# Attention of a four-stage block: where L is sent, where its diagonal is set, and how two of four solution tiles are turned

## The chip, the cores and the metric

One core of a Trainium2 chip. The metric is the time of one execution on the device, in microseconds (us); the profile adds, for one execution, what each engine did and when. Engines: PE is TensorE (PEld its weight loads), DVE is VectorE, ACT is ScalarE, POOL is GpSimd, SP is SyncE, which here only issues DMAs.

## The reference, cut to what matters

The block is x = x + attn_a(LN(x)); x = x + ffn(LN(x)); x = x + attn_b(LN(x)); x = x + ffn(LN(x)), with x of 32 x 256 x 128 in f32. The change touches attn_a alone, a gated delta rule:

```python
def _L0_attn_a_ref(x, Wq, bq, Wk, bk, Wv, bv, Wa, ba, Wb, bb, Wg, bg, Wo, bo):
    q = x @ Wq + bq
    k = x @ Wk + bk
    v = x @ Wv + bv
    k = k / jnp.maximum(jnp.linalg.norm(k, axis=-1, keepdims=True), 1e-12)
    alpha = jax.nn.sigmoid(x @ Wa + ba)
    beta = jax.nn.sigmoid(x @ Wb + bb)
    gate = jax.nn.sigmoid(x @ Wg + bg)
    def step(S, ins):
        q_t, k_t, v_t, a_t, b_t, g_t = ins
        kkT = k_t[:, :, None] * k_t[:, None, :]
        trans = a_t[:, :, None] * (I - b_t[:, :, None] * kkT)
        vkT = v_t[:, :, None] * k_t[:, None, :]
        S = jnp.einsum('bij,bjk->bik', S, trans) + b_t[:, :, None] * vkT
        o = jnp.einsum('bc,bcd->bd', q_t, S) * g_t
        return (S, o)
    ...
    y = jnp.swapaxes(o, 0, 1) @ Wo + bo
```

## The kernel before, in words

The recurrence over 256 tokens is not stepped. For every batch entry the kernel forms a lower triangular matrix L of products of keys, weighted by beta and the running product of alpha, inverts it in 128 x 128 tiles, and multiplies the values with the inverse. A group is four tiles of 128 tokens, that is two batch entries of two tiles; there are 16 groups. Each engine runs its own program, in order, and engines meet at semaphores (`pool.wait_ge(LT_out, landed(n))` holds GpSimd until a DMA has landed). `attention_half(b, s, i, e, nxt)` is written once for each engine and called 19 times by `in_order`: in half h, group b = h is begun (k, its norm, L), s = h - 1 has its 16 x 16 diagonal leaves solved, i = h - 2 has the leaves' inverses joined to 128 x 128 (levels 4, 5, 6), e = h - 3 is ended (v, the solution, the output), and nxt = h + 1 is normalised. The order of these pieces on each engine is written out by hand.

The pieces that matter here, each with its line:

- VectorE writes LT, the transposed L, from PSUM (L982, `LTraw_done`). GpSimd sets its diagonal to 1 with an affine_select of 128 x 512 (L572, `LT_done`).
- SP sends LT to memory (L473, `LT_out`) and brings the 32 leaves of 16 x 16 back, one leaf a partition (L484, tile leafV, `leaf_in`). Its order within a half is: the solved leaves of the previous group out (L469, tile leafR), LT out (L473), those solved leaves back as the diagonal of R (L479, `R_in`), LT's leaves in (L484).
- GpSimd solves the leaves in 14 steps of two instructions each (L543 the product into leaf_tmp, L547 the subtraction in leafV), chained by `leaf_step`. Between step 3 and step 4 it takes kinv, the inverse norm of k, by a power (L566), for which VectorE sums the squares of k (L1015) and clips the sum (L1017, `kmax_done`). Ahead of the leaf steps stand, in each half, the xb add of the residual and the output's bias (L556) and the rstd of the layer norm (var L523, rstd L526), which waits for VectorE's statistics (mv, L942). VectorE's shift (L949) waits for rstd.
- VectorE makes leafR from leafV (L1062, `leaf_done`), transposes R into T (L1007), and adds v's bias (L1010, `v_done`). v1 (L1022, `v1_done`) subtracts a correction from the second tile of each batch entry, that is tiles 1 and 3 of a group.
- PE multiplies T by L (times_M, L1436) and by R (times_T, L1443) to join the inverse, forms w0 = R v for tiles 0 and 2 (L1462), which ScalarE copies to w0tok, the correction from it (L1485), and then WT, the transposed solution of all four tiles, as products of vtok and Rm (L1497). It transposes with an identity (abc L1476, kT L1507).

In the order of SP's half, the wait that the change edits stands here:

```python
if s is not None:
    n, k = s
    sp.wait_ge(leaf_done, done(n))
    sp.dma_start(dram_leaves(R_dram[k % 2]), leaf_grid(leafR[k % 2][:, :])).then_inc(R_out, 16)
if b is not None:
    n, k = b
    sp.wait_ge(LT_done, done(n))
    sp.dma_start(dram_tiles(LT_dram[k % 2]), tile4(LT[k][:, 0:GROUP])).then_inc(LT_out, 16)
```

Of the kernel before, what the change touches and what calls it, by code (L numbers as in the profile page):

```python
# [14 lines left out]
GROUP_TILES = 4  # L15
# [6 lines left out]
LEAF = 16  # L22
# [48 lines left out]
def build(nc, x_in, Wq, bq, Wk, bk, Wv, bv, Wa, ba, Wb, bb, Wg, bg, Wo, bo,  # L71
# [7 lines left out]
    with ctx:  # L79
# [202 lines left out]
        TILE_LEAF = LEAF * P + LEAF  # L282
        LEAF_STEPS = 2 * (LEAF - 2)

# [122 lines left out]
        def _(sp):  # L407
# [56 lines left out]
            def leaves_half(b, s, i, e, nxt):  # L464
# [5 lines left out]
                if b is not None:  # L470
                    n, k = b
                    sp.wait_ge(LT_done, done(n))
                    sp.dma_start(dram_tiles(LT_dram[k % 2]), tile4(LT[k][:, 0:GROUP])).then_inc(LT_out, 16)  # L473
# [39 lines left out]
        def _(pool):  # L513
# [18 lines left out]
            def leaf_steps(n, k, first, last):  # L532

                V = leaf_grid(leafV[k % 2][:, :])
                for s in range(first, last):
                    below = LEAF - 1 - s
                    prod = leaf_tmp[:, 0:s * below].rearrange("r (c t) -> r c t", t=below)
                    at = LEAF_STEPS * n + 2 * (s - 1)
                    if s == 1:
                        pool.wait_ge(leaf_in, landed(n))  # L540
                    if at > 0:
                        pool.wait_ge(leaf_step, at)
                    nc.gpsimd.tensor_tensor(prod, V[:, s:s + 1, s + 1:LEAF].broadcast_to([leaf_rows, s, below]),  # L543
                                            V[:, 0:s, s:s + 1].broadcast_to([leaf_rows, s, below]),
                                            ALU.mult).then_inc(leaf_step, 1)
                    pool.wait_ge(leaf_step, at + 1)
                    nc.gpsimd.tensor_tensor(V[:, 0:s, s + 1:LEAF], V[:, 0:s, s + 1:LEAF], prod,  # L547
                                            ALU.subtract).then_inc(leaf_step, 1)

            def attention_half(b, s, i, e, nxt):  # L550
# [18 lines left out]
                if b is not None:  # L569
                    n, k = b  # L570
                    pool.wait_ge(LTraw_done, done(n))
                    nc.gpsimd.affine_select(out=tile4(LT[k][:, 0:GROUP]), in_=tile4(LT[k][:, 0:GROUP]),  # L572
                                            compare_op=ALU.not_equal, fill=1.0, base=0,
                                            pattern=[[0, GROUP_TILES], [-1, P]], channel_multiplier=1).then_inc(LT_done, 1)
# [342 lines left out]
        def _(dve):  # L917
# [69 lines left out]
            def attention_half(b, s, i, e, nxt):  # L987
# [15 lines left out]
                if i is not None:  # L1003
# [3 lines left out]
                    nc.vector.transpose(Tm[k % 2], Rm[k % 2]).then_inc(T_done, 1)  # L1007
                    dve.wait_ge(v_mm, done(n))
                    dve.wait_ge(WT_mm, done(n - 2))
                    nc.vector.tensor_tensor(tile4(vtok[k % 2]), tile4(begin_bank[2][:, :]), per_tile(bv_row[:, :]),  # L1010
                                            ALU.add).then_inc(v_done, 1)
                if b is not None:
# [3 lines left out]
                    dve.wait_ge(kss_done, done(n))  # L1016
                    nc.vector.tensor_scalar(kss[k % 2], kss[k % 2], 1e-24, None, ALU.max).then_inc(kmax_done, 1)  # L1017
                if e is not None:
                    n, k = e
# [391 lines left out]
        def _(pe):  # L1411
# [35 lines left out]
            def attention_half(b, s, i, e, nxt):  # L1447
# [44 lines left out]
                if e is not None:  # L1492
                    n, k = e
                    pe.wait_ge(v1_done, done(n))
                    pe.wait_ge(og_done, done(n - 1))
                    for t in range(GROUP_TILES):
                        last = mm(end_bank[2][:, cols(t)], vtok[k % 2][:, cols(t)], Rm[k % 2][:, cols(t)], start=True, stop=True)  # L1497
                    last.then_inc(WT_mm, 1)
# [360 lines left out]
```

## Time and profile before

| | us |
|---|---|
| median of 3 runs | 910.61 (907.99 to 913.01) |
| the profiled execution | 907.54 |
| its span, first to last instruction | 905.7 |
| PE busy in it | 805.3 (89%) |
| DVE busy | 633.0 (70%) |
| ACT busy | 531.3 (59%) |
| POOL busy | 468.5 (52%) |

The profile is of one execution. A row of a timeline gives the start in us from the span's start, the duration, the engine, the line, the operation, the tiles as out<-in with their shapes, the count, and in brackets how long the engine sat idle before it and what ended that. The granted clock of PE is 0.954 of full speed over the span.

### The profile page before, as it was taken

The page shows a single profiled execution, that of the slowest core. Times are in us where ns is not written, and L with a number is a line of the kernel's source. Part 1 is how long each engine was busy: PE and PEld are TensorE (multiplying, and loading weights), DVE is VectorE, ACT ScalarE, POOL GpSimd, SP SyncE. Part 2 cuts the span into 40 slices and gives each one's busy share as a digit, 9 for nine tenths or more (in the row PEclk, how much of TensorE's full clock was granted, in tenths as well). Part 3 has the DMA queues.
Part 4 walks back from the last instruction along what each step waited for, and adds up shares of the span by engine and source line. Part 5 has one row for each costly group of instructions (what it writes and reads, how often), then busy time and mean ns, then how long its engine had stood idle before and what let it go on. Part 6 is the DMA issues. An engine that isn't in the chain of part 4 may idle for free.

```text
span 905.7 us, 16757 instructions
## 1 busy us (share of the span) xinstructions
PE 805.3 (89%) x5274; PEld 589.0 (65%) x5274; DVE 633.0 (70%) x1758; ACT 531.3 (59%) x1037; POOL 468.5 (52%) x803
## 2 busy tenths in 40 slices
PE   1369999999999886999748899999999999879997
PEld 1258888888888674777634465655655555547776
DVE  1357787877787536777665778888878766547775
ACT  2225434443443335777445778888887878647775
POOL 0366666666667501222132489769769866832221
PEclk9979999999999899999856999999999999969999
DMA  7411111111211100000000000000000000001111
GB/s 214 104 28 48 33 27 37 44 28 28 54 27 28 30 11 1 1 0 0 1 1 7 0 2 8 1 1 1 8 1 2 8 1 1 1 1 47 46 45 49
DMA packets 57734, 22.02 MB, mean 24 GB/s; under 512 B 20960, under 2 KB 57312, under 8 KB 57664
## 3 DMA queue, kind: packets, MB, share of 16 engines
q1 hardware_dynamic: 57664, 21.13, 9.2%
q8 instruction: 38, 0.62, 0.3%
q14 instruction: 32, 0.26, 0.1%
HBM read 11.49 MB, written 9.63 MB: 23 GB/s over the span
## 4 chain that ended last, share of the span: by engine, by line
PE 59%; POOL 12%; issue 11%; DVE 7%; DMA 6%; ACT 2%; SPq 0%; POOLq 0%; ACTq 0%; DVEq 0%
PE bank L1619 10%; PE bank L1681 6%; PE bank L1598 4%; PE bank L1599 4%; PE bank L1708 4%; POOL leafV L547 4%; POOL leaf_tmp L543 4%; PE bank L1800 3%; PE bank L1685 3%; PE bank L1722 3%; PE bank L1695 3%; PE bank L1694 2%; DMA ff<-R_dram 2%; PE bank L1716 2%; PE bank L1779 2%
## 5 line engine op out<-in xcount | busy, mean ns | idle before, releaser
L1306 DVE SCALAR_TENSOR_TENSOR arena<-bank,convw_sb,arena 128x510 f32<-128x510 f32 (+2 forms) x192 | 142.6, 745 | 37.7 <-ACT arena L824 32.9
L523 POOL TENSOR_TENSOR var_eps<-mv,eps_cols 128x4 f32<-128x4 f32 x66 | 14.0, 212 | 277.9 <-DVE mv L928 164.9
L600 POOL TENSOR_TENSOR arena<-arena 128x768 f32<-128x768 f32 x64 | 114.9, 1815 | 12.9 <-ACT arena L851 12.9
L1619 PEld LDWEIGHTS bank<-downT,ff 128*128 128x128 f32 x768 | 89.5, 192 | 8.5 <-DVE ff L1127 6.2
L1619 PE MATMUL bank<-downT,ff 128*128 128x128 f32 x768 | 91.3, 275 | 2.1 <-DVE ff L1127 2.1
L793 ACT ACTIVATE ff<-bank 128x512 f32<-128x512 f32 x96 | 56.8, 592 | 57.0 <-PE bank L1599 57.0
L706 ACT ACTIVATE xn<-x_all,shift,rstd 128x128 f32<-128x128 f32 x136 | 55.6, 480 | 36.3 <-DVE shift L949 36.3
L1681 PE MATMUL bank<-xnT,win_sb 128*128 128x512 f32 x128 | 72.5, 651 | 3.1 <-DVE arena L1306 3.1
L713 ACT ACTIVATE ff<-bank 128x256 f32<-128x256 f32 (+2 forms) x80 | 34.0, 424 | 66.8 <-PE bank L1443 37.7
L845 ACT ACTIVATE arena<-bank 128x384 f32<-128x384 f32 x128 | 60.0, 490 | 22.1 <-PE bank L1697 21.8
L543 POOL TENSOR_TENSOR leaf_tmp<-leafV 32x14 f32<-32x14 f32 (+6 forms) x224 | 55.8, 249 | 32.8 <-DMA leafV<-LT_dram 17.7
L547 POOL TENSOR_TENSOR leafV<-leafV,leaf_tmp 32x14 f32<-32x14 f32 (+6 forms) x224 | 62.3, 278 | 17.6
L526 POOL TENSOR_TENSOR rstd<-var_eps,half_neg 128x4 f32<-128x4 f32 x66 | 67.4, 1021 | 5.6 <-ACT xn L706 0.6
L1127 DVE SCALAR_TENSOR_TENSOR ff<-bank,ff 128x512 f32<-128x512 f32 x96 | 64.3, 687 | 2.1 <-ACT ff L793 0.7
L689 ACT ACTIVATE xnT<-bank 128x512 f32<-128x512 f32 x34 | 20.2, 596 | 76.6 <-PE bank L1430 76.6
L982 DVE SCALAR_TENSOR_TENSOR arena<-bank,arena 128x256 f32<-128x256 f32 (+1 forms) x128 | 44.6, 410 | 25.4 <-PE bank L1515 16.7
L606 POOL TENSOR_TENSOR arena<-arena 128x512 f32<-128x512 f32 x32 | 40.2, 1270 | 38.5 <-DVE arena L1313 38.3
L824 ACT ACTIVATE arena<-bank,convb_sb,convw_sb 128x512 f32<-128x512 f32 x64 | 49.8, 778 | 12.0 <-PE bank L1681 12.0
L696 ACT ACTIVATE xn<-x_all,shift,rstd 128x128 f32 (+1 forms) x128 | 52.4, 482 | 0.1
L1708 PE MATMUL bank<-arena 128*64 128x256 f32 (+1 forms) x512 | 48.4, 332 | 1.7 <-DVE x_all L1178 1.2
L1430 PE MATMUL bank<-tab,xn 128*128 128x128 f32 x136 | 24.9, 314 | 26.8 <-issue 15.6
L1708 PEld LDWEIGHTS bank<-arena 128*64 128x64 f32 x512 | 31.8, 136 | 24.3 <-issue 13.7
(191 smaller groups left out, 2041.0 us busy)
## 6 DMA issues: line engine op xcount, KB each, us to landing
LT_dram<-arena SPq DMA_DIRECT2D x16, 256.0 KB, 2.4
ff<-R_dram SPq DMA_DIRECT2D x16, 256.0 KB, 2.9
out<-x_all SPq DMA_DIRECT2D x8, 512.0 KB, 3.2
x_all<-in_L_attn_a_x SPq DMA_DIRECT2D x7, 512.0 KB, 7.1
tab<-in_tables SPq DMA_DIRECT2D x1, 513.0 KB, 5.3
x_all<-in_L_attn_a_x SPq DMA_DIRECT2D x2, 256.0 KB, 3.1
R_dram<-tab SPq DMA_DIRECT2D x2, 256.0 KB, 2.7
leafV<-LT_dram SPq DMA_DIRECT2D x16, 32.0 KB, 2.7
```

Source lines behind the costliest of these rows:

```text
L526: nc.gpsimd.tensor_tensor(rstd[u][:, :], var_eps[u][:, :], half_neg[:, :], ALU.pow).then_inc(rstd_done, 1)
L543: nc.gpsimd.tensor_tensor(prod, V[:, s:s + 1, s + 1:LEAF].broadcast_to([leaf_rows, s, below]), V[:, 0:s, s:s + 1].broadcast_to([leaf_rows, ...
L547: nc.gpsimd.tensor_tensor(V[:, 0:s, s + 1:LEAF], V[:, 0:s, s + 1:LEAF], prod, ALU.subtract).then_inc(leaf_step, 1)
L600: nc.gpsimd.tensor_tensor(score[h], cb[g % 2], hgam[h], ALU.mult).then_inc(score_done, 1)
L706: last = nc.scalar.activation(xn[u][:, cols(t)], x_all[:, n % GROUPS * GROUP + t * P:n % GROUPS * GROUP + (t + 1) * P], ACT.Identity, scal ...
L793: nc.scalar.activation(silu_g[u][:, j, :], bank[u][(1, 3, 1)[j]][:, :], ACT.Silu, scale=DEQUANT).then_inc(silu_done[u], 1)
L845: nc.scalar.activation(hgam[h][:, batch * TRI:(batch + 1) * TRI], step_bank[batch][:, 0:TRI], ACT.Exp).then_inc(hgam_done, 1)
L1127: nc.vector.scalar_tensor_tensor(hidT[u][:, j, :], bank[u][(2, 0, 2)[j]][:, :], DEQUANT, silu_g[u][:, j, :], ALU.mult, ALU.mult).then_inc( ...
L1306: nc.vector.scalar_tensor_tensor(acc_of[:, :, s:SEQ], src_of[:, :, 0:SEQ - s], convw_sb[:, r, TAPS - 1 - s:TAPS - s], acc_of[:, :, s:SEQ], ...
L1619: last = mm(to, hidT[u][:, j, cols(t)], downT[:, j, :], start=(j == 0), stop=(j == FF_BLOCKS - 1))
L1681: mm(conv_bank[r % 2][:, :], win_sb[:, INNER + r * P:INNER + (r + 1) * P], xnT[b % XNT_SETS][:, :], start=True, stop=True).then_inc(conv_m ...
L1708: last = mm(y_bank[r][k * HEAD_DIM:(k + 1) * HEAD_DIM, batch * SEQ + c * P:(batch + 1) * SEQ], x_of[:, 2 * batch + c, h * HEAD_DIM:(h + 1) ...
```

## The change

Five edits in one diff. SP sends LT once it is written, with the diagonal not yet set. GpSimd's affine_select, which still sets the diagonal of LT in place, waits until LT has been read by that DMA. The leaf solve begins with a memset that sets the diagonal of the 16 x 16 leaves, and `LEAF_STEPS` counts it. VectorE's bias add of v moves behind the sum of the squares of k. PE turns w0tok for tiles 0 and 2 by transposes, ahead of its wait for v1, and forms WT by products for tiles 1 and 3 alone.

```diff
--- before.py
+++ after.py
@@ -280,7 +280,7 @@
 
         GROUPS = PAIRS * STREAMS
         TILE_LEAF = LEAF * P + LEAF
-        LEAF_STEPS = 2 * (LEAF - 2)
+        LEAF_STEPS = 2 * (LEAF - 2) + 1
 
         def group_at(n):
 
@@ -469,7 +469,7 @@
                     sp.dma_start(dram_leaves(R_dram[k % 2]), leaf_grid(leafR[k % 2][:, :])).then_inc(R_out, 16)
                 if b is not None:
                     n, k = b
-                    sp.wait_ge(LT_done, done(n))
+                    sp.wait_ge(LTraw_done, done(n))
                     sp.dma_start(dram_tiles(LT_dram[k % 2]), tile4(LT[k][:, 0:GROUP])).then_inc(LT_out, 16)
                 if s is not None:
                     n, k = s
@@ -535,11 +535,14 @@
                 for s in range(first, last):
                     below = LEAF - 1 - s
                     prod = leaf_tmp[:, 0:s * below].rearrange("r (c t) -> r c t", t=below)
-                    at = LEAF_STEPS * n + 2 * (s - 1)
+                    at = LEAF_STEPS * n + 2 * (s - 1) + 1
                     if s == 1:
                         pool.wait_ge(leaf_in, landed(n))
-                    if at > 0:
-                        pool.wait_ge(leaf_step, at)
+                        pool.wait_ge(LT_done, done(n))
+                        if n > 0:
+                            pool.wait_ge(leaf_step, at - 1)
+                        nc.gpsimd.memset(leafV[k % 2][:, 0:LEAF * LEAF:LEAF + 1], 1.0).then_inc(leaf_step, 1)
+                    pool.wait_ge(leaf_step, at)
                     nc.gpsimd.tensor_tensor(prod, V[:, s:s + 1, s + 1:LEAF].broadcast_to([leaf_rows, s, below]),
                                             V[:, 0:s, s:s + 1].broadcast_to([leaf_rows, s, below]),
                                             ALU.mult).then_inc(leaf_step, 1)
@@ -569,6 +572,7 @@
                 if b is not None:
                     n, k = b
                     pool.wait_ge(LTraw_done, done(n))
+                    pool.wait_ge(LT_out, landed(n))
                     nc.gpsimd.affine_select(out=tile4(LT[k][:, 0:GROUP]), in_=tile4(LT[k][:, 0:GROUP]),
                                             compare_op=ALU.not_equal, fill=1.0, base=0,
                                             pattern=[[0, GROUP_TILES], [-1, P]], channel_multiplier=1).then_inc(LT_done, 1)
@@ -1005,16 +1009,18 @@
                     dve.wait_ge(R_in, landed(n))
                     dve.wait_ge(R6_mm, done(n - 2))
                     nc.vector.transpose(Tm[k % 2], Rm[k % 2]).then_inc(T_done, 1)
-                    dve.wait_ge(v_mm, done(n))
-                    dve.wait_ge(WT_mm, done(n - 2))
-                    nc.vector.tensor_tensor(tile4(vtok[k % 2]), tile4(begin_bank[2][:, :]), per_tile(bv_row[:, :]),
-                                            ALU.add).then_inc(v_done, 1)
                 if b is not None:
                     n, k = b
                     dve.wait_ge(ksq_done, done(n))
                     nc.vector.tensor_reduce(kss[k % 2], tile4(ksq[k % 2]), AX.X, ALU.add).then_inc(kss_done, 1)
                     dve.wait_ge(kss_done, done(n))
                     nc.vector.tensor_scalar(kss[k % 2], kss[k % 2], 1e-24, None, ALU.max).then_inc(kmax_done, 1)
+                if i is not None:
+                    n, k = i
+                    dve.wait_ge(v_mm, done(n))
+                    dve.wait_ge(WT_mm, done(n - 2))
+                    nc.vector.tensor_tensor(tile4(vtok[k % 2]), tile4(begin_bank[2][:, :]), per_tile(bv_row[:, :]),
+                                            ALU.add).then_inc(v_done, 1)
                 if e is not None:
                     n, k = e
                     dve.wait_ge(corr_mm, done(n))
@@ -1491,9 +1497,11 @@
                     times_M(n, k, 4, Z4_mm)
                 if e is not None:
                     n, k = e
+                    pe.wait_ge(og_done, done(n - 1))
+                    for t in range(BATCHES):
+                        nc.tensor.transpose(end_bank[2][:, cols(2 * t)], w0tok[k % 2][:, cols(t)], ident)
                     pe.wait_ge(v1_done, done(n))
-                    pe.wait_ge(og_done, done(n - 1))
-                    for t in range(GROUP_TILES):
+                    for t in range(1, GROUP_TILES, 2):
                         last = mm(end_bank[2][:, cols(t)], vtok[k % 2][:, cols(t)], Rm[k % 2][:, cols(t)], start=True, stop=True)
                     last.then_inc(WT_mm, 1)
                 if i is not None:
```

## Rows read from the trace of the kernel before

**Rows 1.** The page: the span, and busy us of each engine.

```profile
span 905.7 us, 16757 instructions
...
PE 805.3 (89%) x5274; PEld 589.0 (65%) x5274; DVE 633.0 (70%) x1758; ACT 531.3 (59%) x1037; POOL 468.5 (52%) x803
```

**Rows 2.** Windows: stretch, length, busy us by engine, granted clock, DMA share, GB/s.

```profile
200.00:250.00 50.00, 48.61 (x368) 42.05 (x368) 38.99 (x115) 20.42 (x45) 33.46 (x95) 1.00 0.16 37
```

**Rows 3.** The chain of waits in order of time: start, us, what.

```profile
174.17 2.42 DMA LT_dram<-arena
176.61 3.18 DMA leafV<-LT_dram
...
191.51 4.59 DMA LT_dram<-arena
...
251.83 1.16 PE bank L1497 x8
```

**Rows 4.** Timeline of GpSimd: a first memset, then the steady half from 226.03.

```profile
0.73 0.10 POOL L514 MEMSET half_neg<- 128x4 f32 x1 [0.29 <-POOLq L1846]
...
85.80 0.63 POOL L572 TENSOR_SCALAR_AFFINE_SELECT arena<-arena 128x512 f32<-128x512 f32 x1
...
226.03 0.63 POOL L572 TENSOR_SCALAR_AFFINE_SELECT arena<-arena 128x512 f32<-128x512 f32 x1
226.64 1.43 POOL L556 TENSOR_TENSOR arena<-x_all,bo_row 128x512 f32<-128x512 f32 x1
230.84 0.20 POOL L523 TENSOR_TENSOR var_eps<-mv,eps_cols 128x4 f32<-128x4 f32 x1 [2.77 <-DVE mv L942]
231.12 1.02 POOL L526 TENSOR_TENSOR rstd<-var_eps,half_neg 128x4 f32<-128x4 f32 x1
232.35 0.20 POOL L543 TENSOR_TENSOR leaf_tmp<-leafV 32x14 f32<-32x14 f32 x1 [0.21 <-DMA leafV<-LT_dram]
...
234.46 1.01 POOL L566 TENSOR_TENSOR arena<-arena,half_neg 128x4 f32<-128x4 f32 x1 [0.38 <-DVE arena L1017]
...
243.11 0.63 POOL L572 TENSOR_SCALAR_AFFINE_SELECT arena<-arena 128x512 f32<-128x512 f32 x1
...
294.32 0.63 POOL L572 TENSOR_SCALAR_AFFINE_SELECT arena<-arena 128x512 f32<-128x512 f32 x1
```

**Rows 5.** Timeline of SP's queue: the first LT, then the steady half's DMAs.

```profile
37.14 0.36 SPq L473 DMA_DIRECT2D LT_dram<-arena  x1
...
227.34 0.48 SPq L473 DMA_DIRECT2D LT_dram<-arena  x1
...
229.78 0.32 SPq L484 DMA_DIRECT2D leafV<-LT_dram  x1
```

**Rows 6.** Timeline of VectorE in the steady half: leafR, T, v1.

```profile
226.11 0.83 DVE L1062 SCALAR_TENSOR_TENSOR leafR<-leafV,tab 32x256 f32<-32x256 f32 x1 [0.98 <-POOL leafV L547]
...
232.31 0.70 DVE L1007 STREAM_TRANSPOSE ff<-ff 128x512 f32<-128x512 f32 x1
...
234.29 0.41 DVE L1022 TENSOR_TENSOR arena<-arena,bank 128x256 f32<-128x256 f32 x1
```

**Rows 7.** Single lines: ns min/median/max, first and last start.

```profile
L1062 DVE SCALAR_TENSOR_TENSOR leafR<-leafV,tab x16: 394/830/903, 51.9 to 313.5; 32x256 f32<-32x256 f32 x16
L556 POOL TENSOR_TENSOR arena<-x_all,bo_row x16: 1257/1427/1433, 70.6 to 319.0; 128x512 f32<-128x512 f32 x16
```

**Rows 8.** Timeline of PE: the steady half, then the first half of the tail.

```profile
232.57 0.60 PE L1476 MATMUL bank<-tab,arena 128*128 128x128 f32 x4
...
234.76 1.16 PE L1497 MATMUL bank<-ff,arena 128*128 128x128 f32 x8 [0.31 <-DVE arena L1022]
235.75 1.00 PE L1443 MATMUL bank<-ff 128*128 128x64 f32 x8
...
304.02 1.97 PE L1436 MATMUL bank<-ff,arena 128*128 128x64 f32 x8 [2.91 <-DVE ff L1007]
305.78 2.02 PE L1497 MATMUL bank<-ff,arena 128*128 128x128 f32 x8
```

## The prediction

> **What bounds the kernel now.** I read the page's shares first, then a window of the attention, then the chain of waits, then the engines' timelines through one steady half.
>
> The attention is the first part of a span of 905.7 us; the profiled execution took 907.54 [rows 1]. Everything the diff touches lies in it, so the feed-forward and state-space stages cost the same before and after, and only their start moves. In the middle of the attention PE is busy 48.61 of 50 us [rows 2], which looks like a TensorE bound. The chain of waits says that it is one only part of the time. In an earlier half it goes over the DMA of LT out (2.42 us) and the DMA of the leaves in (3.18); in a later one over PE, entered at the transposed product WT (L1497) [rows 3]. So two loops of nearly the same length compete, and shortening one shows only down to the other.
>
> The unit is the half (one group begun, one solved, one inverted, one ended). I mark it by E, the end of GpSimd's leaf steps, where affine_select starts today. From E at 85.80 to E at 294.32 there are 12 halves: 208.52 us, 17.38 each; a quiet one, bound by PE, takes 243.11 - 226.03 = 17.08 [rows 4].
>
> GpSimd in that half: affine_select at E, the xb add at E + 0.61, then 2.77 us idle until VectorE has the statistics (mv), var at 230.84, rstd at 231.12 (1.02), 0.21 idle for the leaves, the first leaf step at 232.35, the next E at 243.11 [rows 4]. Those 2.77 us are what the change spends.
>
> **The change, part by part.**
>
> **1. L travels when written.** SP now waits for LTraw_done instead of LT_done. But SP is in order: in each half it first waits for leaf_done of the previous group, sends R, and only then looks at LT. VectorE writes LTraw ahead of leafR, so leaf_done is the later of the two. LT's DMA goes at 227.34, 0.40 after leafR ends (226.11 + 0.83 = 226.94) and 0.68 after affine_select has ended [rows 4 to 6]. So in a steady half the new wait releases nothing. It helps where SP has no R to send: the first group, whose LT goes at 37.14 [rows 5] right behind its affine_select, and then by the 0.6 us of that instruction.
>
> **2. affine_select waits for LT_out.** This is the cost. GpSimd is in order: behind affine_select stand xb, var, rstd and the next leaf solve; behind rstd stands VectorE's shift, behind shift its transpose of R (T), the sum of ksq and v1; behind those PE's times_M and WT. What was done in the shadow of two DMAs now comes after the first of them.
>
> One gain comes with it. leafR takes 0.830 us in the median and 0.394 at its shortest [rows 7]; in the steady half it starts 0.08 after affine_select does and ends 0.28 after that one's 0.63 us are over [rows 4, 6], as if it stood behind it. Once affine_select is moved away they no longer meet, so I take 0.39; at worst 0.83 stays. The xb add is 1.427 in the median, beside leafR, and 1.257 at its shortest [rows 7]; I take 1.26.
> By the Trainium skill (SBUF — State Buffer, in its rules on the ports of VectorE and GpSimd), a VectorE instruction with two SBUF inputs and a GpSimd one that reads SBUF shut each other out for a whole instruction. The trace agrees, with 0.830 against 0.394; by the rule 12 halves gain 5.3 us here, and without it nothing.
>
> GpSimd's loop from E, new: leafR done at 0.08 + 0.39 = 0.47; LT's DMA issued 0.40 later, 0.87; landed 2.44 later (227.34 to 229.78, where SP goes on), 3.31 [rows 5, 6]; affine_select at 3.36, 0.61 to the next; xb from 3.97, 1.26 and 0.03 of spacing; var from 5.26 (0.28 to the next); rstd from 5.54 (1.02), done at 6.56 [rows 4]. The leaves' DMA lands 2.57 after its issue (229.78 to 232.35), at 5.88, or at 6.49 with the 3.18 of the earlier half [rows 3 to 5]. So rstd is now last, not the DMA, by 0.1 to 0.7.
>
> **3. The memset of the leaf's diagonal** is one more GpSimd instruction per group, 32 x 16 elements. A memset of 128 x 4 takes 0.10; the smallest leaf step 0.20 [rows 4]. Bounds: 0.13 below, 0.65 above (affine_select's 128 x 512). I take 0.20, nearest the small ones. First leaf step at 6.56 + 0.04 + 0.20 = E + 6.80.
>
> The steps themselves: 243.11 - 232.35 = 10.76, less the 0.38 that kinv waited for VectorE [rows 4], 10.38. New period 6.80 + 10.38 = 17.18, against 17.38: 12 x -0.20 = -2.4 us. Against the halves that PE bounds it is a loss of 0.1, against those that the DMAs bound a gain.
>
> **4. WT.** Tiles 0 and 2 of each group become transposes of w0tok ahead of the wait for v1_done. Four f32 transposes take 0.60 with the latency of the last, four products 1.16, or 0.99 to the next start [rows 8]; with 0.16 of latency off either, two of each save (0.99 - 0.44) / 2, some 0.25. The 0.31 that PE idled for v1 [rows 8] is filled too. PE's loop becomes 17.08 - 0.54 = 16.54 or so. Shorter than 17.18, it hides this saving in the steady halves; PE then waits for T and v1, less than 1 us a half. The other conditions, w0_done and og_done, have been met earlier in PE's order.
>
> **5. The sum of ksq ahead of v's bias.** The same instructions in another order: T starts at 232.31 and v1 at 234.29 either way [rows 6]. kmax comes one add earlier, which removes kinv's wait of 0.38, already taken out above. v is late for nobody: PE's q product, which overwrites the bank that v is read from, stands far behind WT in PE's order. In the tail there is no ksq, so nothing.
>
> **Ends.** Start-up: the first two halves gain about 0.5 each from part 1 and the free leafR, the third gives it back to the chain of part 2; I take +0.2 at E = 85.80, bounds ±0.8. Tail: in the last three halves there is no solve to wait for, and PE and VectorE alternate. In the first of them WT takes 2.02 instead of 1.16 [rows 8], so half as many products save 0.45; the other two save 0.3 to 0.45. Together -1.2.
>
> Sum: +0.2 - 2.4 - 1.2 = -3.4 us, to 904.1 for the profiled execution. That one lies 3.1 us below the median of the runs shown (910.61); the same step from the median gives 907.2. I say 907.
>
> **Rivals.**
>
> A. *The chain of part 2 is shorter than worked out, and PE becomes the bound.* For it: every wait that I put into the chain is taken from one half, and rstd leads the leaves by little. Against: its links are durations from rows, in series on one engine. At the floor of 16.54 the 12 halves give -10.1, the sum -11.1: 899.5 from the median. It decides from a period of 17.1 down: there the step passes 0.5% (4.6 us, about what a measurement of this kernel can tell from no change).
>
> B. *LT's DMA lands late, with GpSimd behind it.* One half had 4.59 instead of 2.42 [rows 3]; until now xb, var and rstd did not wait for it. If the mean were 0.8 us above 2.44, the halves would cost 9.6 more: +6.2, 916.8. It decides from +0.65 us per half. Against: the half at 174.17 has 2.42 and the one at 227.34 2.44 [rows 3, 5].
>
> C. *TensorE's clock falls.* After 2.91 us idle, times_M takes 1.97, where times_T of the same shape takes 1.00 in the steady half [rows 8]: the lower of the clock's two levels. The late rstd makes PE wait in every half. If 3 us of PE's work per half ran at half rate, 1.5 x 12 = +18: 925. Against: with gaps of 0.31 the granted clock is 1.00 [rows 2, 8], and I work out no gap as long as 1 us. By the Trainium skill (TensorE: Matmul & The Clock Gate, Part 1) activity releases the clock and idleness takes it back. The row after the idle 2.91 us agrees.
>
> D. *GpSimd's wait is hidden and PE's saving as well*, so that only the tail is left: -1.2, 909.4, inside the forecast's own range.
>
> **How the numbers follow.** The forecast (period 17.1 to 17.5, D with it) 0.52, of which a tenth already passes 0.5%; A 0.31; B 0.13; C 0.04. The forecast's own range is 905 to 912. The whole range takes in A almost to its floor and the nearer half of B; memset and leafR at their worse bounds (+0.45 and +0.44 per half, +10.7 together) would reach above it. So 900 to 915. Faster by over 0.5%: 0.36 (A and that tenth of the forecast); slower: 0.16 (nearly all of B and C); within it: 0.48.
>
> **What would show it.** After: LT's DMA still 0.4 us behind leafR; leafR at 0.39; affine_select 3.4 us behind the last leaf step, with GpSimd idle ahead of it until LT has landed; rstd directly behind xb, with no wait for mv; the chain of waits through rstd, shift and T rather than the leaves; WT with half the products; E to E at 17.2. I am wrong if GpSimd still waits for mv or for the leaves, if leafR stays at 0.83, or if PE's granted clock leaves 1.00 in the middle of the attention.

## The result, and the profile after

The changed kernel takes 919.3 us in the median of 11 runs (914.3 to 922.57), the kernel before 907.91 beside it (11 runs, 905.98 to 916.08): a ratio of 1.011 [1.0079, 1.0141]. It is slower by 10 to 11 us; 907.0 in a range of 900 to 915 was forecast. The profiled execution took 917.46 us; its page, against [rows 1]:

```profile
span 915.7 us, 16710 instructions
...
PE 816.4 (89%) x5242; PEld 591.2 (65%) x5242; DVE 628.0 (69%) x1758; ACT 532.8 (58%) x1037; POOL 467.6 (51%) x819
```

PE issues 32 instructions fewer, as the change says, and is busy 11.1 us longer. The same products must have run slower somewhere, so the clock comes next. The windows of after (columns as in [rows 2]), one of the attention and two of the early state-space stage:

```profile
200.00:250.00 50.00, 48.70 (x364) 41.82 (x365) 39.00 (x119) 20.70 (x46) 32.46 (x97) 1.00 0.15 36
451.00:520.00 69.00, 51.26 (x197) 30.71 (x198) 43.46 (x143) 39.43 (x76) 22.42 (x21) 0.61 0.01 3
520.00:600.00 80.00, 79.13 (x464) 47.17 (x462) 64.78 (x144) 63.59 (x116) 61.02 (x52) 0.94 0.01 3
```

The last two of before, which were not looked at for the prediction:

```profile
451.00:520.00 69.00, 49.43 (x208) 30.59 (x208) 45.64 (x150) 41.12 (x78) 23.92 (x22) 0.69 0.01 3
520.00:600.00 80.00, 78.94 (x487) 47.66 (x488) 64.90 (x153) 65.46 (x119) 62.04 (x54) 0.98 0.01 3
```

In the attention the granted clock is 1.00 in both. In the state-space stage, which the diff does not touch, it is 0.61 where it was 0.69, and 0.94 where it was 0.98, with fewer matmuls done (x208 and x197; with the window of after moved by the 2.17 us by which it enters the stage later, 0.62 and x200).

**Where the time goes.** Marks that both kernels pass say at which point the time is lost. The last x_all add of the attention on VectorE, before and after:

```profile
346.98 0.69 DVE L1081 TENSOR_TENSOR x_all<-bank,arena 128x512 f32<-128x512 f32 x1 [1.25 <-PE bank L1560]
```

```profile
349.11 0.69 DVE L1087 TENSOR_TENSOR x_all<-bank,arena 128x512 f32<-128x512 f32 x1 [1.25 <-PE bank L1568]
```

Then ScalarE's first convolution tap of the state-space stage, which comes once per block of work, 64 times; the 1st, 17th, 33rd and 64th, of before:

```profile
482.29 0.78 ACT L824 ACTIVATE arena<-bank,convb_sb,convw_sb 128x512 f32<-128x512 f32 x1 [2.82 <-PE bank L1681]
...
561.88 0.77 ACT L824 ACTIVATE arena<-bank,convb_sb,convw_sb 128x512 f32<-128x512 f32 x1
...
639.39 0.78 ACT L824 ACTIVATE arena<-bank,convb_sb,convw_sb 128x512 f32<-128x512 f32 x1
...
775.57 0.78 ACT L824 ACTIVATE arena<-bank,convb_sb,convw_sb 128x512 f32<-128x512 f32 x1 [0.35 <-PE bank L1681]
```

and of after:

```profile
484.46 0.78 ACT L828 ACTIVATE arena<-bank,convb_sb,convw_sb 128x512 f32<-128x512 f32 x1 [2.82 <-PE bank L1689]
...
568.24 0.77 ACT L828 ACTIVATE arena<-bank,convb_sb,convw_sb 128x512 f32<-128x512 f32 x1
...
647.26 0.77 ACT L828 ACTIVATE arena<-bank,convb_sb,convw_sb 128x512 f32<-128x512 f32 x1
...
783.45 0.78 ACT L828 ACTIVATE arena<-bank,convb_sb,convw_sb 128x512 f32<-128x512 f32 x1 [0.36 <-PE bank L1689]
```

The last x_all add of the kernel, before and after, and SP's wait for the output's last DMA behind it (total, times, longest), in the same order:

```profile
901.39 0.69 DVE L1114 SCALAR_TENSOR_TENSOR x_all<-bank,x_all 128x512 f32<-128x512 f32 x1 [3.04 <-PE bank L1619]
```

```profile
909.89 0.69 DVE L1120 SCALAR_TENSOR_TENSOR x_all<-bank,x_all 128x512 f32<-128x512 f32 x1 [3.04 <-PE bank L1627]
```

```profile
SPq L79 <- DMA out<-x_all: 2.8, 1, 2.8
```

```profile
SPq L79 <- DMA out<-x_all: 4.2, 1, 4.2
```

| stretch | before | after | lost |
|---|---|---|---|
| to the last add of the attention | 346.98 | 349.11 | 2.13 |
| from there to the 1st tap (feed-forward, and the opening of the state-space stage) | 135.31 | 135.35 | 0.04 |
| 1st to 17th tap | 79.59 | 83.78 | 4.19 |
| 17th to 33rd | 77.51 | 79.02 | 1.51 |
| 33rd to 64th | 136.18 | 136.19 | 0.01 |
| 64th tap to the last add of the kernel | 125.82 | 126.44 | 0.62 |
| from there to the end | 4.31 | 5.81 | 1.50 |

So 2 of the 10 us of this execution are lost in the attention, 8 behind it: 5.7 in the first 32 blocks of the state-space stage, and 1.5 behind the last add, where the output's last DMA takes longer. That DMA starts after PE's last instruction, so PE's clock cannot lengthen it, and the wait repeats: it is 4.2 to 4.6 us in all seven profiles of whole kernels that turn w0tok by transposes, and 2.8 in the six that do not. Why is open. The stretch with the feed-forward stage, and the steady part of the state-space stage, are the same to 0.04 us. One of the places where the 5.7 us are lost is a product on PE (out of arena, 128x256, 8 instructions), first of before, then of after:

```profile
600.74 1.55 PE L1722 MATMUL bank<-arena 128*128 128x256 f32 x8 [0.43 <-issue]
```

```profile
607.10 2.56 PE L1730 MATMUL bank<-arena 128*128 128x256 f32 x8 [0.43 <-issue]
```

PE idled 0.43 us ahead of it in both. The granted clock during this product is 1.00 before and 0.57 after (607.10 to 609.66): in before it ran at the upper of the clock's two levels (2.4 GHz), in after mostly at the lower (1.2 GHz).

**The attention.** GpSimd in two halves of after, against [rows 4]:

```profile
248.47 0.64 POOL L576 TENSOR_SCALAR_AFFINE_SELECT arena<-arena 128x512 f32<-128x512 f32 x1 [4.05 <-DMA LT_dram<-arena]
...
252.25 0.11 POOL L544 MEMSET leafV<- 32x16 f32 x1 [0.64 <-DMA leafV<-LT_dram]
...
266.29 0.64 POOL L576 TENSOR_SCALAR_AFFINE_SELECT arena<-arena 128x512 f32<-128x512 f32 x1 [3.46 <-DMA LT_dram<-arena]
266.90 1.27 POOL L559 TENSOR_TENSOR arena<-x_all,bo_row 128x512 f32<-128x512 f32 x1
268.13 0.19 POOL L523 TENSOR_TENSOR var_eps<-mv,eps_cols 128x4 f32<-128x4 f32 x1
268.40 1.02 POOL L526 TENSOR_TENSOR rstd<-var_eps,half_neg 128x4 f32<-128x4 f32 x1
269.37 0.12 POOL L544 MEMSET leafV<- 32x16 f32 x1
269.56 0.20 POOL L546 TENSOR_TENSOR leaf_tmp<-leafV 32x14 f32<-32x14 f32 x1
```

SP's queue in the same halves, against [rows 5], and VectorE's leafR of the second, against [rows 6]:

```profile
245.28 0.48 SPq L473 DMA_DIRECT2D LT_dram<-arena  x1
...
248.29 0.35 SPq L484 DMA_DIRECT2D leafV<-LT_dram  x1
...
263.68 0.48 SPq L473 DMA_DIRECT2D LT_dram<-arena  x1
...
266.11 0.32 SPq L484 DMA_DIRECT2D leafV<-LT_dram  x1
```

```profile
262.86 0.41 DVE L1068 SCALAR_TENSOR_TENSOR leafR<-leafV,tab 32x256 f32<-32x256 f32 x1 [1.23 <-POOL leafV L550]
```

The second half is the one that was forecast: LT goes 0.41 us behind leafR (262.86 + 0.41 to 263.68), GpSimd idles 3.46 us for LT, xb, var and rstd follow without a wait, and the memset stands behind rstd. In the first, LT takes longer (245.28 to 248.29, 3.01 us) and the leaves come 3.96 us after their issue, so that the memset waits for them. What GpSimd waited for from 85 to 300 us, of after (total, times, longest):

```profile
POOL arena L576 <- DMA LT_dram<-arena: 39.5, 11, 4.3
POOL arena L576 <- DVE x_all L1087: 3.5, 1, 3.5
POOL leafV L544 <- DMA leafV<-LT_dram: 3.3, 6, 1.0
```

and of before:

```profile
POOL var_eps L523 <- DVE mv L942: 32.9, 12, 2.8
POOL leaf_tmp L543 <- DMA leafV<-LT_dram: 9.8, 12, 1.9
POOL arena L566 <- DVE arena L1017: 1.1, 5, 0.4
```

(One of the twelve waits for LT is put down to the x_all add.) 43.8 us of waiting have become 46.3. The wait for mv is gone and the one for LT has come in its place, as the change arranges; the wait for the leaves has not gone.

### The profile page after: what moved, and what is told of

Read it like the earlier page. It is cut to its first block, busy times and chain, and to the rows that moved or that the text cites. A ratio compares the mean times of both kernels' runs of the same rounds, so it can differ in the third digit from the quotient of the medians.

```text
span 915.7 us, 16710 instructions
## 1 busy us (share of the span) xinstructions
PE 816.4 (89%) x5242; PEld 591.2 (65%) x5242; DVE 628.0 (69%) x1758; ACT 532.8 (58%) x1037; POOL 467.6 (51%) x819
## 4 chain that ended last, share of the span: by engine, by line
PE 55%; POOL 16%; issue 12%; DMA 6%; DVE 5%; ACT 1%; SPq 0%; POOLq 0%; ACTq 0%; DVEq 0%
PE bank L1627 9%; PE bank L1689 7%; POOL leafV L550 5%; POOL leaf_tmp L546 4%; PE bank L1716 4%; PE bank L1607 4%; PE bank L1606 4%; DMA LT_dram<-arena 4%; PE bank L1693 3%; PE bank L1808 3%; PE bank L1703 3%; PE bank L1730 3%; DMA leafV<-LT_dram 2%; PE bank L1702 2%; PE bank L1724 2%
```

## The experiments

Two questions: what the attention costs by itself, and why stages lose time whose instructions are the same. A, B and C in the expectations are theories formed after the result: A, GpSimd's wait in the attention; B, TensorE's clock behind it, by chance from one execution to the next (B1) or by the moment at which the stage begins (B2); C, the transposes and order of PE.

**Parts 1 to 3 alone.** The changed kernel with VectorE's and PE's edits undone:

```diff
                     nc.vector.transpose(Tm[k % 2], Rm[k % 2]).then_inc(T_done, 1)
+                    dve.wait_ge(v_mm, done(n))
+                    dve.wait_ge(WT_mm, done(n - 2))
+                    nc.vector.tensor_tensor(tile4(vtok[k % 2]), ...
...
-                    for t in range(BATCHES):
-                        nc.tensor.transpose(end_bank[2][:, cols(2 * t)], w0tok[k % 2][:, cols(t)], ident)
                     pe.wait_ge(v1_done, done(n))
-                    for t in range(1, GROUP_TILES, 2):
+                    pe.wait_ge(og_done, done(n - 1))
+                    for t in range(GROUP_TILES):
```

> Only LT sent when written, affine_select behind LT_out, and the memset; WT and the order of the sum of ksq as before. Theory A (the loss is GpSimd's wait for LT's DMA): the attention ends about 3 us later than in the kernel before (2.1 as in the changed kernel and 1.2 for the tail that PE's part gave), and the time is that of the changed kernel or 1 us above it, ratio about 1.011. Theory B (the loss is in the first 55 us of the state-space stage, by TensorE's granted clock, and comes and goes by chance from execution to execution): attention as under A, but the state-space stage is that of the kernel before in some executions, and the ratio is near 1.004. Theory C (the loss comes with PE's transposes or VectorE's order): ratio 1.00.

**Parts 4 and 5 alone.** The kernel before with these edits only:

```diff
-                    pe.wait_ge(v1_done, done(n))
                     pe.wait_ge(og_done, done(n - 1))
-                    for t in range(GROUP_TILES):
+                    for t in range(BATCHES):
+                        nc.tensor.transpose(end_bank[2][:, cols(2 * t)], w0tok[k % 2][:, cols(t)], ident)
+                    pe.wait_ge(v1_done, done(n))
+                    for t in range(1, GROUP_TILES, 2):
...
                     nc.vector.transpose(Tm[k % 2], Rm[k % 2]).then_inc(T_done, 1)
-                    dve.wait_ge(v_mm, done(n))
...
```

> Only the transposes in WT and the sum of ksq ahead of v's bias; L as before. Theory A: the attention ends 1 to 3 us earlier than before, since the DMA-bound halves keep 17.3 and the PE-bound ones fall towards 16.9; ratio 0.996 to 0.999. Theory B: the same attention, with a ratio anywhere from 0.995 to 1.005 by the state-space stage. Theory C: ratio about 1.01.

**Both kernels again**, unchanged, on the chip of these two experiments:

> The kernel before, word for word, as a second profile of it. Theory A: attention ends at 349 us give or take 1, and the state-space stage from its first conv product to its last output product takes 323 us as in the first profile. Theory B: the same attention, but the state-space stage differs from the first profile by some us, with a different granted clock in its first 55 us. Ratio 1.00 under both.

> The changed kernel, word for word, as a second profile of it. Theory A: attention ends 2 us later than before and the state-space stage again takes about 330 us, so something in the change sets that too. Theory B: the state-space stage takes anything between 323 and 330 us. Ratio 1.011 under A, 1.003 to 1.011 under B.

| kernel | median us (lowest to highest, runs) | ratio to before [interval] | 1st to 17th tap |
|---|---|---|---|
| before, beside them | 909.62 (905.19 to 919.11, 29) | | |
| before again | 908.91 (906.28 to 918.65, 12) | 0.9995 [0.9964, 1.0025] | 79.61 |
| after again | 920.04 (918.33 to 920.99, 6) | 1.0102 [1.0063, 1.014] | 82.72 |
| parts 1 to 3 | 916.04 (912.38 to 924.07, 12) | 1.0067 [1.0029, 1.0106] | 85.35 |
| parts 4 and 5 | 915.83 (910.55 to 922.57, 12) | 1.0061 [1.0024, 1.0097] | 82.74 |

Either half of the change makes the kernel slower, and in the profiles of both the untouched stage is 3 to 6 us longer than the 79.6 of before. No part of the diff is the culprit by itself, which speaks for B. Against chance alone speaks that both repeats went as their theory A had it: the stage of before is the same again, and that of after loses again, 3.1 us to the 17th tap and 4.7 from there to the 33rd (82.22 for 77.51). So it is more than one unlucky execution; but before has runs up to 919 too. The profiled execution of parts 1 to 3 took 923.35, near the top of its range. The attention's last add stands at 355.66 and 348.12 in the two (346.98 in before), where 3 us later and 1 to 3 us earlier were expected.

**The attention by itself.** Four kernels that leave out everything behind the attention, so that their outputs are its result:

```diff
-            ffn(0)
+            return
...
-                    sp.wait_ge(x_done, upto((PHASES - 1) * PAIRS + k + 1, u))
+                    sp.wait_ge(x_done, upto(k + 1, u))
```

The kernel before:

> The kernel before, cut off behind the attention (no feed-forward, no state-space stage; the output is x after the attention). Both theories: some 350 us with a spread of 2 us at most. It is the base for the three that follow.

The changed kernel:

> The changed kernel, cut off behind the attention in the same way. Theory A (all of the loss of 8 to 10 us arises in the attention, and the first profile of the changed kernel, 2 us late there, was a lucky one): its median lies 7 to 10 us above that of the cut kernel before. Theory B (the attention loses 2 to 4 us, the rest is lost in the state-space stage): 2 to 4 us above it.

Parts 1 to 3 (the diff of the first experiment):

> L's part alone (sent when written, affine_select behind LT_out, memset), cut off behind the attention. Theory A: 5 to 7 us above the cut kernel before, as the whole kernel with it was. Theory B: 3 to 5 us above.

Parts 4 and 5 (the diff of the second):

> The transposes in WT and the sum of ksq ahead of v's bias alone, cut off behind the attention. Theory A: 5 us above the cut kernel before, as the whole kernel with them was. Theory B: between 2 us below and 1.5 above, so that the 5 us of the whole kernel come from the state-space stage.

| attention of | median us (lowest to highest, 4 runs) | against before | whole kernel against before |
|---|---|---|---|
| before | 352.26 (351.34 to 353.3) | | |
| after | 355.87 (355.01 to 357.25) | +3.6 | +10.4 to +11.4 |
| parts 1 to 3 | 360.18 (358.62 to 362.55) | +7.9 | +6.4 |
| parts 4 and 5 | 353.17 (352.77 to 355.9) | +0.9 | +6.2 |

No variant gains. The changed kernel (3.6) and parts 4 and 5 (0.9) went as theory B said. Parts 1 to 3 lose 7.9, more than either theory allowed: the attention accounts for all that they lose in the whole kernel (6.4). In the whole diff, parts 4 and 5 bring the attention's loss down from 7.9 to 3.6. A large part of that can be the wait that the prediction put down to part 5; in the trace of parts 1 to 3, GpSimd from 85 to 300 us waits for VectorE's clip ahead of kinv (total, times, longest), a wait of which after has none:

```profile
POOL arena L569 <- DVE arena L1021: 3.9, 10, 0.4
```

But the last two columns of the table do not go together: the variant whose attention loses most is not the slowest as a whole. About 7 us of the changed kernel's loss and 5 of that of parts 4 and 5 arise behind the attention, and none of that of parts 1 to 3. That alone would fit theory C. Against it stand the next experiments: delays cost the kernel before, which has no such transposes, more than themselves, and the changed kernel with one reduction keeps them and lies only 2.4 us above before in all.

**A delay and nothing else.** The kernel before with two, then three, reductions added on VectorE between attention and feed-forward (1.34 us each, 1.26 from one start to the next; the columns that they write are written again later):

```diff
             in_order(attention_half, ahead)
+            for j in range(2):
+                nc.vector.tensor_reduce(aneg_row[:, j:j + 1], ff_raw[:, :, :].rearrange('p k h -> p (k h)'), AX.X, ALU.max)
```

> The kernel before with two VectorE reductions of 128 x 1152 (1.26 us each, results overwritten later) behind the attention: the later stages start 2.5 us late, nothing else changes. Theory B1 (the state-space stage's loss comes by chance, in each execution anew, whatever the kernel): the median is 2.5 us above the kernel before, ratio 1.0028, and the spread of the runs is that of before. Theory B2 (the moment at which the later stages start, against the moments at which the granted clock changes, sets how long TensorE stays at the lower level, so that a shift alone costs more than itself): 5 to 9 us above, ratio 1.006 to 1.010, with the attention unchanged.

> The same with three reductions, 3.8 us. Theory B1: 3.8 us above the kernel before, ratio 1.0042. Theory B2: not proportional to the delay: anything from 4 to 10 us, and not 1.5 times what two reductions cost beyond their own time.

Measured: 914.8 (909.45 to 918.57, 12 runs), ratio 1.0059 [1.0025, 1.0092], with two; 916.23 (912.39 to 921.83, 6 runs), 1.0101 [1.0057, 1.0144], with three; before 908.6 beside them (29 runs). By the medians, a delay of 2.5 us costs 6.2, one of 3.8 costs 7.6. The attention's program is that of before, so some 4 us would come from nothing but a later start. The first interval reaches down to 2.3 us and so does not exclude the bare 2.5; the second begins at 5.2, above the bare 3.8. The profiled execution with three is the lowest of its runs (912.39), and its 1st to 17th tap is 79.60; with two (911.87) it is 80.64. The profile of one execution does not show what the median does. The granted clock over the whole run falls in the median: 0.948 for before, 0.9445 with two reductions, 0.941 with three.

The same on the changed kernel, with one reduction and with two:

```diff
             in_order(attention_half, ahead)
+            for j in range(1):
+                nc.vector.tensor_reduce(aneg_row[:, j:j + 1], ff_raw[:, :, :].rearrange('p k h -> p (k h)'), AX.X, ALU.max)
```

> The changed kernel with one VectorE reduction (1.26 us) behind the attention. Theory B1 (the state-space stage's loss falls by chance): 1.3 us above the changed kernel, ratio 1.012. Theory B2 (the moment of the start against the changes of the granted clock sets the loss, differently for each kernel): not above it by that; anything from 8 us below to 3 above, ratio 1.002 to 1.014.

> The same with two reductions, 2.5 us. Theory B1: 2.5 us above the changed kernel, ratio 1.013. Theory B2: not proportional, 6 us below the changed kernel to 5 above; below 1.008 would be its clear sign.

Measured: 912.61 (910.54 to 921.19, 12 runs), ratio 1.0033 [0.9999, 1.0066], with one; 919.23 (912.86 to 920.77, 12 runs), 1.0076 [1.0049, 1.0103], with two. One reduction more makes the changed kernel 7 us *shorter* than the 919.3 and 920.04 of its own two series; two put it back. B1's 1.012 and 1.013 lie above both intervals. With one reduction nine of the 12 runs lie at 910.5 to 913.7, with two reductions ten of the 12 at 917.6 to 920.8. No cost of an instruction explains that. The 80 us from the 1st tap on and the 31 blocks from the 33rd to the 64th tap tell how, first of before:

```profile
482.29:562.29 80.00, 73.81 (x390) 41.48 (x390) 60.52 (x138) 61.20 (x109) 51.52 (x45) 0.90 0.01 2
639.39:775.57 136.18, 135.75 (x823) 78.25 (x823) 104.77 (x191) 108.69 (x192) 102.04 (x78) 1.00 0.01 3
```

of after:

```profile
484.46:564.46 80.00, 76.44 (x365) 40.67 (x365) 58.79 (x125) 58.64 (x103) 48.20 (x42) 0.81 0.01 1
647.26:783.45 136.19, 135.76 (x823) 78.26 (x823) 104.22 (x192) 108.71 (x192) 101.53 (x78) 1.00 0.01 3
```

of after with one reduction:

```profile
485.91:565.91 80.00, 73.68 (x390) 41.46 (x390) 62.02 (x138) 61.17 (x109) 51.53 (x45) 0.90 0.01 2
```

With one reduction the stage is back at a clock of 0.90 and 390 matmul instructions in 80 us, as in before; after has 0.81 and 365. Where the clock is 1.00 (the second rows), before and after do the same 823 in the same time. Over whole runs the median clock is 0.940 and 0.9405 in the two series of after, 0.9485 with one reduction and 0.9415 with two.

**Keeping PE busy there.** If the clock is the cause, products whose result nobody reads, put into PE's gaps at the beginning of the state-space stage, must take the loss away. Seven, in the kernel before and in the changed one:

```diff
+            def warm(n):
+                for _ in range(n):
+                    mm(y_bank[0][:, :], ident, win_sb[:, 0:GROUP], start=True, stop=True)
...
+            warm(2)
             turn_ahead(6)
...
             of_token(4)
+            warm(2)
             of_token(5)
...
+                if e is None and b is not None:
+                    warm(2)
...
+                        if f is None:
+                            warm(1)
```

> The kernel before with seven products more on TensorE (identity by 512 columns into a bank not yet in use, results overwritten), put where TensorE waits at the start of the state-space stage: two ahead of the seventh group's transposes, two between the dt products, two ahead of a conv product of the first half, one in the second half. Theory B (either form): granted clock in the first 55 us of the stage rises earlier and falls less, the stage is 3 to 8 us shorter and the runs lie closer together. Theory A (the stage's loss has another cause, the clock is only its sign): no gain, or a loss of up to 5 us for the products added.

> The changed kernel with the same seven products. Theory B (either form): it lies 3 to 5 us above the warmed kernel before, which is what the cut attention lost, and not 10. Theory A: still 10 us above it.

Measured: the kernel before with them 912.89 (904.81 to 916.72, 12 runs), ratio 1.0026 [0.9991, 1.0062]; the changed one 909.41 (905.58 to 914.79, 12 runs), 1.0013 [0.9987, 1.0039]. The same stretch of the changed kernel with them:

```profile
485.78:565.78 80.00, 74.17 (x418) 41.67 (x417) 66.17 (x143) 63.50 (x114) 54.73 (x48) 1.00 0.01 3
```

The clock is 1.00 from the 1st tap on, with 418 matmul instructions instead of 365 (6 of them are of the added products), and the median is 10 us below the 919.3 and 920.04 without them, although seven products were added. The median clock of its runs is 0.957, above the 0.940 and 0.9405 of after. That the loss in the first 32 blocks is the clock's is shown by this; the last 2.2 us are not, since from the 64th tap to the end this kernel takes 132.35, as after does (132.25). The pair of expectations missed all the same: the changed kernel lies 3.5 us below the warmed kernel before, where theory B had it 3 to 5 above and theory A 10. The kernel before does not gain, as theory A had it, and its clock does not rise either: 0.947 in the median of its runs, 0.948 without the products. In the four of its runs with at least 0.953 it takes 904.8 to 908.3 us, in the other eight 912.6 to 916.7. Why the products raise the clock in the one kernel and seldom in the other is open.

**GpSimd's wait taken out.** The attention alone again, changed, with affine_select one half later, between xb and var, and xb made to wait for leafR, so that xb runs while LT travels:

```diff
+                    if s is not None:
+                        pool.wait_ge(leaf_done, done(s[0] - 1))
...
+                if s is not None:
+                    n, k = s
+                    pool.wait_ge(LTraw_done, done(n))
+                    pool.wait_ge(LT_out, landed(n))
+                    nc.gpsimd.affine_select(out=tile4(LT[k][:, 0:GROUP]), ...
...
-                if b is not None:
-                    n, k = b
-                    pool.wait_ge(LTraw_done, done(n))
-                    pool.wait_ge(LT_out, landed(n))
-                    nc.gpsimd.affine_select(out=tile4(LT[k][:, 0:GROUP]), ...
```

> The changed kernel, cut off behind the attention, with GpSimd's affine_select moved into the next half, between the xb add and rstd, and the xb add made to wait for leafR, so that neither xb nor rstd stands behind LT's DMA. If GpSimd's wait for LT_out is the attention's cost: 1 to 3 us under the cut changed kernel (355.9), so 353 to 355. If the slower landing of the leaves is the cost (3.3 to 4.3 us in the changed kernel instead of 2.5 to 3.2): no gain, 356, with the halves released by the leaves' DMA.

Measured: 353.28 (353.0 to 356.4, 5 runs), 2.6 below the changed attention, 1.0 above that of before. GpSimd in one half of it:

```profile
243.59 1.26 POOL L561 TENSOR_TENSOR arena<-x_all,bo_row 128x512 f32<-128x512 f32 x1 [0.53 <-DVE leafR L1070]
246.89 0.64 POOL L568 TENSOR_SCALAR_AFFINE_SELECT arena<-arena 128x512 f32<-128x512 f32 x1 [2.03 <-DMA LT_dram<-arena]
247.59 0.20 POOL L523 TENSOR_TENSOR var_eps<-mv,eps_cols 128x4 f32<-128x4 f32 x1
247.87 1.02 POOL L526 TENSOR_TENSOR rstd<-var_eps,half_neg 128x4 f32<-128x4 f32 x1
249.85 0.11 POOL L544 MEMSET leafV<- 32x16 f32 x1 [0.97 <-DMA leafV<-LT_dram]
```

rstd ends 0.97 us ahead of the leaves now: with GpSimd's chain shortened, the leaves' DMA is last in this half. By the medians, putting the wait behind more of GpSimd's work was worth 2.6 of the 3.6 us; but two of the five runs (355.66, 356.4) lie among those of the changed attention (355.01 to 357.25), which ran on another chip.

**Both together**, in the whole kernel: this order, and 12 dummy products at the places above (3, 4, 3 and 2 instead of 2, 2, 2 and 1):

```diff
+            warm(3)
             turn_ahead(6)
...
+            warm(4)
             of_token(5)
...
+                    warm(3)
...
+                            warm(2)
```

> That order in the whole changed kernel, with 13 products more on TensorE at the start of the state-space stage (three, four, three and two at the places of the earlier seven, one of them counted in the second half). Theory B: 904 to 908, below both kernels, ratio 0.993 to 0.999, with less time at the lower clock than in either. Theory A: 915 or more.

Measured: 906.6 (902.28 to 907.68, 7 runs), ratio 0.9919 [0.9887, 0.995] to 910.2 (24 runs) beside it. It is the fastest version of the study, 0.8% faster than before. The median clock of its runs is 0.959, that of before beside it 0.9455. Its profiled execution took 907.65, near the top of its range, and there the 1st to 17th tap takes 79.59, as in before. How its gain divides between the two edits was not measured in the whole kernel.

## Why the prediction was wrong

**The failed step.** "The feed-forward and state-space stages cost the same before and after, and only their start moves." The feed-forward stage does (96.98 us from the attention's last add to its own last one, 97.04 after). The state-space stage does not: what moved is its start, and with it the stretches in which TensorE's clock is at its lower level. Some 7 of the 10 to 11 us are lost behind the attention; in the profiled execution 5.7 in the first 32 blocks, which are the clock's, and 1.5 in the output's last DMA, which are not. The runs show the clock's part three ways: the same code has 365 instead of 390 matmul instructions in 80 us at 0.81 instead of 0.90; a delay alone costs the kernel before 6.2 and 7.6 us for 2.5 and 3.8; and one more reduction, or seven useless products, makes the changed kernel 7 to 10 us shorter. The window that would have warned was at hand: 451 to 520 us of before stands at 0.69, while the prediction looked at 200 to 250, at 1.00 [rows 2]. Rival C named the mechanism, but in the attention, where the clock stayed at 1.00.

Not settled is what makes one start good and another bad. The executions of the changed kernel whose 1st tap came at 484.46 and 486.14 lost time there and the one at 485.91, with a reduction, did not; the kernel before with three reductions started at 487.14 and lost nothing (79.60), the changed one with two at 487.07 and took 84.10. So it is no simple function of the start. By the Trainium skill (TensorE: Matmul & The Clock Gate, Part 1), what watches PE's activity runs on freely and does not begin anew with a kernel. By that alone executions of one kernel would spread, and a delay would add no more than itself; before does spread (905 to 919), but the medians move by more, by 7 us for 1.26. An effect of the added instructions on the program's layout was not excluded.

**The second failed term** is the leaves' DMA. I took 2.57 to 3.18 us after the issue, and from this "rstd is now last, not the DMA". From the rows of after it is 3.96 in one half (248.29 to 252.25) and at most 3.26 in another (266.11 to 269.37), and in 6 of 12 halves the memset waits for it, 3.3 us in all. That is the prediction's own sign of being wrong, "if GpSimd still waits for mv or for the leaves". The two halves that I took are too few: in the halves of before from 85 to 300 us it takes 1.97 to 3.67, and the longest would by itself have put the leaves behind rstd (3.31 + 3.67 = 6.98 for 6.56):

```profile
106.85 0.32 SPq L484 DMA_DIRECT2D leafV<-LT_dram  x1
```

```profile
110.52 0.20 POOL L543 TENSOR_TENSOR leaf_tmp<-leafV 32x14 f32<-32x14 f32 x1 [1.39 <-DMA leafV<-LT_dram]
```

LT itself was late too: twelve waits of 3.46 would be 41.5, and it is 43.0. Against a quiet half of 17.12 the twelve halves from 86.82 to 297.38 (starts of leafR) take 210.56 us, 17.55 each: 5.1 more, of which these 4.8 are the bulk. In before they take 208.51. So the halves lost 2.05 instead of gaining 2.4. This is the mechanism of rival B, with its price spread over two DMAs. Why the leaves land later than in before (3.54 to 4.29 in those six halves) is open.

Step by step:

- Part 1 releases nothing in a steady half: right (0.41 behind leafR).
- The chain of part 2 in a quiet half: right. memset to memset is 17.12 in quiet halves; 17.18 was forecast. leafR fell from 0.83 to 0.41 and xb to 1.27, as taken.
- Part 3: the memset takes 0.12, and the leaf step starts 0.19 after it does; 0.20 was taken.
- Part 4: no run has it without part 5. The quiet halves follow GpSimd's chain (17.12), so it gave them nothing, as said; parts 4 and 5 alone raised the attention's median by 0.9, with runs that overlap those of before.
- Part 5: kinv's wait is gone, as said; in the trace without parts 4 and 5 it stands at 3.9 us.
- Ends: the start-up cost 0.94 (leafR of the third group at 86.82 for 85.88), not 0.2; the tail gained 0.86 (346.98 - 294.39 = 52.59 for 349.11 - 297.38 = 51.73), not 1.2.

Two slips of the working decide nothing: 0.25 + 0.31 is 0.56, not 0.54, and in rival C 3 us of work at half rate would cost 3 us more, not 1.5.

The sum for the attention was -3.4; by the marks it is +0.94 + 2.05 - 0.86 = +2.13, and +3.6 by the kernels cut off behind it.

## What to carry to other kernels

Before writing that an untouched stage costs the same, look at its granted clock: a stage that runs with PE's clock partly at the lower level can change its time when its start moves, here by more than half of the whole loss. Judge such a change with the stage cut off and by itself, and try a pure delay and a few useless products in the gaps as controls, over many runs, since one profile does not show the median. And where a wait for a DMA is put ahead of an in-order engine's other work, price it by the DMA's late landings, not by its quiet ones.

## What the runs showed of the hardware

- The same 16 blocks of the state-space stage took 75.80 us (1st to 17th tap; with the added products) at a clock of 1.00, 79.59 at 0.90 and 83.78 at 0.81 in the 80 us from the 1st tap on.
- Removing work can cost and adding it can pay: 1.26 us more on VectorE took 7 us off the changed kernel's median.
- The DMA of the leaves (32 KB), issued behind those of LT and R (256 KB each) on the same queue, lands at widely different times after its issue: the chains of waits have it at 1.91 us at its quickest in before, at 4.25 at its slowest in after.
- The output's last DMA (512 KB) kept SP waiting 2.8 us in the six profiles of whole kernels without transposes in WT and 4.2 to 4.6 in the seven that turn w0tok by transposes.
- leafR on VectorE takes 0.83 us where GpSimd's affine_select runs beside it, 0.41 where that one stands elsewhere.
